# Attention scores from two fp32r parts on 48 stacked rows, two heads in one array, in place of three bf16 parts on 96 rows

## What was changed

Each projected value is split in two fp32r parts, held in four bytes each. A score is the sum of three part products on 48 rows. Two of a group's heads stand on rows 0 to 47, the other two on rows 64 to 111, so that a half of a unit is two matmuls on different rows of the array and in different PSUM banks. The split loses one ScalarE and one VectorE instruction per job; the stored parts take 8 bytes per value where they took 6. The bytes of a group's load are as before (96 rows, half as many elements of twice the size). The weighing matmuls have 17 columns instead of 32. Two groups of the cross output share the 32 rows of a strip, so its projection takes two matmuls per product of a tile where it took four.

```diff
-PARTS = 3
-ROWS = 6 * HD
-Q_PART = [0, 1, 2, 0, 1, 0]
-K_PART = [0, 0, 0, 1, 1, 2]
+PARTS = 2
+ROWS = 3 * HD
+Q_PART = [0, 0, 1]
+K_PART = [0, 1, 0]
+VD = HD + 1
...
 # act_split: the second instruction of a job goes
-                    a.copy(parts[:, i % 4, 1, 0:width], rest[:, i % 2, 0:width]).then_inc(sem("cut_mid"), 1)
...
 # dve_split
-                    v.scalar_tensor_tensor(rest[:, j % 2, 0:width], PS[:, j % 4, 0:width],
-                                           0.0 if bias is None else bias, parts[:, j % 4, 0, 0:width], ALU.add,
-                                           ALU.subtract).then_inc(sem("cut_rest"), 1)
...
-                    v.tensor_tensor(parts[:, i % 4, 2, 0:width], rest[:, i % 2, 0:width],
-                                    parts[:, i % 4, 1, 0:width], ALU.subtract).then_inc(sem("cut_lo"), 1)
+                v.scalar_tensor_tensor(parts[:, j % 4, 1, 0:width], PS[:, j % 4, 0:width],
+                                       0.0 if bias is None else bias, parts[:, j % 4, 0, 0:width].bitcast(F32),
+                                       ALU.add, ALU.subtract).then_inc(sem("cut_lo"), 1)
...
+        def rows_of(self, gh):
+            return slice(64 * (gh // 2), 64 * (gh // 2) + self.rows)
...
 # order: the keys of self attention, copied into the order of the heads
-            eng.tensor_copy(kx_s[0:ROWS, k].rearrange("p h (c r) -> p c h r", r=32),
-                            kraw[0:ROWS].rearrange("p c (h r) -> p c h r", r=32)).then_inc(self.s("ordered"), 1)
+            eng.tensor_copy(kx_s[:, k].rearrange("p h (c r) -> p c h r", r=32),
+                            kraw.rearrange("p c (h r) -> p c h r", r=32)).then_inc(self.s("ordered"), 1)
...
 # scores
-                for gh in (2 * half, 2 * half + 1):
-                    m = self.keys(j)
-                    mm = pe.matmul(PS[0:m, 2 * self.buffer(2 * lu + half) + gh % 2, :], self.k_tile(gl, gh, j), self.queries(gl, gh), start=True,
-                                   stop=True)
+                m = self.keys(j)
+                for h in range(2):
+                    gh = 2 * h + half
+                    mm = pe.matmul(PS[0:m, 2 * self.buffer(2 * lu + half) + h, :], self.k_tile(gl, gh, j),
+                                   self.queries(gl, gh), start=True, stop=True)
...
 # weigh
-                mm = pe.matmul(PS[32 * gh:32 * gh + 32, 6 + gl % 2, :], vg[0:m, gl % 2, j, gh, :],
+                mm = pe.matmul(PS[32 * gh:32 * gh + VD, 6 + gl % 2, :], vg[0:m, gl % 2, j, gh, :],
...
 # act
-                        a.activation(probs[0:m, lu % 2, 2 * half:2 * half + 2], PS[0:m, b0:b0 + 2, :],
+                        a.activation(probs[0:m, lu % 2, half:4:2], PS[0:m, b0:b0 + 2, :],
...
 # pe_out_cross
-            for hg in range(4):
-                mm = pe.matmul(PS[:, t % 4, 0:D], cT[:, 4 * b + hg, P * (t % 4):P * (t % 4) + P], wox[:, hg, :],
-                               start=hg == 0, stop=hg == 3)
+            for hp in range(2):
+                mm = pe.matmul(PS[:, t % 4, 0:D], cT[:, 2 * b + hp, P * (t % 4):P * (t % 4) + P], wox[:, hp, :],
+                               start=hp == 0, stop=hp == 1)
```

More of the change, by code:

```diff
@@ L32 @@
 XLAST = SK - (XT - 1) * P
-KB = 401
+KJ = 401
+KB = 402
 KB0 = [0, KB, 2 * KB, SK - KB]
@@ L73, in dram @@
         return nc.dram_tensor(name, shape, dt, kind="Internal").ap()
[L75 to L79, removed]
+    qk_self = dram("qk_self", (B, 2, PARTS, D, S), F32)
+    q_cross = dram("q_cross", (GROUPS, PARTS, 64, S), F32)
+    k_cross = dram("k_cross", (GROUPS, PARTS, 64, SKP), F32)
+    m_self = dram("m_self", (B, 2, HEADS, S // 2), F32)
+    m_cross = dram("m_cross", (GROUPS, 4, S), F32)
     x_slots = dram("x_slots", (SLOT_TILES * P, D), F32)
@@ L125, in build @@
     vself, o = arena.at(base, (TILES, 4, ST, HD))
[L126 to L129, removed]
+    kraw, o = arena.at(o, (HEADS, S // 2))
+    qx_s, o = arena.at(o, (2, HEADS, S // 2), F32R)
+    kx_s, o_s = arena.at(o, (2, 8, S), F32R)
     vcross, o = arena.at(base, (GROUPS, XT, 64))
     o_kx = o
[L133 to L136, removed]
+    kx_c, o = arena.at(o, (2, 2, SK + 1), F32R)
+    qx_c, o_c = arena.at(o, (2, 2, S), F32R)
+    ctx_sb, o = arena.at(o_kx, (2, KC, SK + 1))
+    parts, o_parts = arena.at(max(o, o_c, o_s - 4 * PARTS * S), (4, PARTS, S), F32R)
+    assert o_parts >= max(o_s, o_c)
+    o_p = o_parts
     probs, o = arena.at(o_p, (2, 4, S))
-    rest, _ = arena.at(o_p + 6 * S, (2, S))
     cxT, _ = arena.at(o_p, (2, KC, P))
-    vg, o = arena.at(o, (2, XT, 4, 32))
-    nmax, o = arena.at(o, (2, 16), BF16)
+    vg, o = arena.at(o, (2, XT, 4, VD))
+    nmax, o = arena.at(o, (2, 16), F32R)
     assert o <= WORDS
-    parts, _ = arena.at(o_p - 2 * PARTS * S, (4, PARTS, S), BF16)
     w13_in, _ = arena.at(base, (EXPERTS, KC, 2 * HID))
@@ L306, in pe_split @@
                     before(pe, it, j)
-                pe.wait_ge(sem("cut_rest"), it * len(jobs) + base + j + 1)
+                pe.wait_ge(sem("cut_lo"), it * len(jobs) + base + j + 1)
                 for c in range(KC):
@@ L315, in act_split @@
             jobs = plan(it)
[L316 to L327, removed]
-                    a.copy(parts[:, i % 4, 1, 0:width], rest[:, i % 2, 0:width]).then_inc(sem("cut_mid"), 1)
+            for j, (_, _, width, bias, _) in enumerate(jobs):
+                a.wait_ge(sem("cut_ps"), it * len(jobs) + base + j + 1)
+                a.wait_ge(sem(f"cut_sent{j % 4}"),
+                          it * (len(jobs) // 4 * LOT) + (base // 4 + j // 4 + 1) * LOT)
+                a.activation(parts[:, j % 4, 0, 0:width], PS[:, j % 4, 0:width], ACT.Identity,
+                             bias=0.0 if bias is None else bias).then_inc(sem("cut_hi"), 1)
@@ L330, in dve_split @@
     def dve_split(v, base, its, plan):
         if base == 0:
-            v.sem_inc(sem("cut_rest"), 4)
-            v.sem_inc(sem("cut_lo"), 2)
+            v.sem_inc(sem("cut_lo"), 4)
         with times(v, its) as it:
             jobs = plan(it)
[L337 to L341, removed]
-                    v.scalar_tensor_tensor(rest[:, j % 2, 0:width], PS[:, j % 4, 0:width],
-                                           0.0 if bias is None else bias, parts[:, j % 4, 0, 0:width], ALU.add,
-                                           ALU.subtract).then_inc(sem("cut_rest"), 1)
-                if j > 0:
-                    i, width = j - 1, jobs[j - 1][2]
-                    v.wait_ge(sem("cut_mid"), it * len(jobs) + base + i + 1)
-                    v.tensor_tensor(parts[:, i % 4, 2, 0:width], rest[:, i % 2, 0:width],
-                                    parts[:, i % 4, 1, 0:width], ALU.subtract).then_inc(sem("cut_lo"), 1)
+            for j, (_, _, width, bias, _) in enumerate(jobs):
+                v.wait_ge(sem("cut_hi"), it * len(jobs) + base + j + 1)
+                v.scalar_tensor_tensor(parts[:, j % 4, 1, 0:width], PS[:, j % 4, 0:width],
+                                       0.0 if bias is None else bias, parts[:, j % 4, 0, 0:width].bitcast(F32),
+                                       ALU.add, ALU.subtract).then_inc(sem("cut_lo"), 1)
@@ L357, in sp_split @@
             for j, (_, _, width, _, targets) in enumerate(jobs):
-                sp.wait_ge(sem("cut_lo"), it * len(jobs) + base + j + 3)
+                sp.wait_ge(sem("cut_lo"), it * len(jobs) + base + j + 5)
                 for p0, p1, dst in targets:
-                    sp.dma_start(dst, parts[p0:p1, j % 4, :, 0:width]).then_inc(sem(f"cut_sent{j % 4}"), 16)
+                    sp.dma_start(dst, parts[p0:p1, j % 4, :, 0:width].bitcast(F32)).then_inc(sem(f"cut_sent{j % 4}"), 16)
     def wait_sent(eng, jobs):
@@ L372, in plan_self @@
                 jobs.append((lambda c, w=w, half=half: wqk[:, w, c, half * P:half * P + P],
-                             lambda c: xT[:, c, ds(it * S, S)], S, bqk_sb[:, w, half:half + 1],
+                             lambda c: xT[:, c, ds(it * S, S)].rearrange("p (i h r) -> p h i r", i=ST, h=2), S,
+                             bqk_sb[:, w, half:half + 1],
                              [(0, 64, rows[0:64]), (64, P, rows[64:P])]))
@@ L395, in plan_k @@
             for half in range(KC):
-                for k0 in range(0, SK, KB):
-                    n = min(KB, SK - k0)
+                for k0 in range(0, SK, KJ):
+                    n = min(KJ, SK - k0)
                     jobs.append((lambda c, half=half: wx[:, 1, c, half * P:half * P + P],
@@ L443, in __init__ @@
             self.halves = 2 * self.per * self.tiles
-            self.steps = 4 if self.selfa else 6
-            self.dmas = (6 if self.selfa else 12) + shifted
+            self.steps = 4 if self.selfa else 5
+            self.dmas = (6 if self.selfa else 12) + 2 * shifted
         def s(self, name):
@@ L451, in keys @@
             return P if self.selfa or j < XT - 1 else XLAST
+        def rows_of(self, gh):
+            return slice(64 * (gh // 2), 64 * (gh // 2) + self.rows)
```

(80 more changed lines are left out.)

37 lines of the change are left out of this document (19 added, 18 removed).

## The program it belongs to

```python
x = x + self_attn(layernorm(x))           # 16 heads of 16; reshape(B*16, 512, 16) without a transpose
x = x + cross_attn(layernorm(x), ctx)     # 16 heads of 16, 512 queries, 1601 keys
x = x + moe(layernorm(x))                 # 8 experts, top 2, and a shared expert

# both attentions, for each batch and head:
scores = q @ k.T / sqrt(16)               # (512, 16) @ (16, keys)
out = softmax(scores) @ v                 # (512, keys) @ (keys, 16)
# then the heads side by side, times Wo (256, 256)
```

## Where the time went without the edit

| | |
|---|---|
| time, median of 3 runs | 1140.48 us (1138.37 to 1144.01) |
| span of the profiled execution | 1136.1 us |
| TensorE matmuls (PE), busy | 982.0 us, 86% |
| ScalarE (ACT), busy | 729.1 us, 64% |
| VectorE (DVE), busy | 381.4 us, 34% |
| chain that ended last | PE 55%, issue 15%, DMA 11%, DVE 7%, POOL 6%, ACT 3% |
| PE, ACT busy in 470 to 840 us (cross attention) | 361.7, 360.2 of 370 us, granted clock 1.00 |
| PE, ACT busy in 125 to 230 us (self attention) | 91.3, 87.0 of 105 us, granted clock 0.93 |

### Its profile

How to read it: one execution, slowest core, us unless ns; L and a number is a source line. 1 busy time by engine, 2 the same in 40 slices (tenths; PEclk the granted TensorE clock), 3 DMA queues, 4 the chain that set the end, 5 groups by cost and what they waited for, 6 DMA issues and landing times.

```text
span 1136.1 us, 17608 instructions
## 1 busy us (share of the span) xinstructions
PE 982.0 (86%) x5096; PEld 432.0 (38%) x5097; DVE 381.4 (34%) x871; ACT 729.1 (64%) x980; POOL 200.2 (18%) x219
## 2 busy tenths in 40 slices
PE   5891997795985978999999999999996896799994
PEld 3350221124743731222222222222224654588853
DVE  4832213224663141111111111111112675477743
ACT  3433996792344448999999999999991254333310
POOL 4300000022670110000000000000000047022365
PEclk9895998898997988999999999999998999799998
DMA  4599596944056376334344443333300472233234
GB/s 132 129 151 115 50 112 69 96 169 173 1 138 183 95 163 112 59 57 65 65 71 64 66 68 57 57 57 57 57 0 3 167 263 102 73 99 101 83 118 124
DMA packets 82706, 108.56 MB, mean 96 GB/s; under 512 B 9793, under 2 KB 69442, under 8 KB 82402
## 3 DMA queue, kind: packets, MB, share of 16 engines
q1 hardware_dynamic: 76242, 85.13, 40.6%
q0 software_dynamic: 6416, 22.87, 6.2%
HBM read 71.91 MB, written 36.05 MB: 95 GB/s over the span
## 4 chain that ended last, share of the span: by engine, by line
PE 55%; issue 15%; DMA 11%; DVE 7%; POOL 6%; ACT 3%; SPq 2%; POOLq 0%; ACTq 0%; DVEq 0%; PEldq 0%
PE psum L588 21%; PE psum L572 20%; DMA sb<-qk_self 6%; PE psum L854 4%; PE psum L309 4%; DMA k_cross<-sb 3%; PE psum L894 3%; POOL sb L1324 2%; POOL sb L960 2%; POOL x_slots L931 2%; SPq L490 2%; ACT sb L604 2%; DVE sb L348 1%; DVE sb L240 1%; PE psum L802 1%
## 5 line engine op out<-in xcount | busy, mean ns | idle before, releaser
L604 ACT ACTIVATE sb<-psum 128x1024 f32<-128x1024 f32 (+1 forms) x544 | 525.1, 1022 | 30.6 <-PE psum L572 24.5
L572 PE MATMUL psum<-sb,sb 96*128 96x512 bf16 (+1 forms) x1088 | 289.6, 388 | 32.5 <-DVE sb L430 23.8
L588 PE MATMUL psum<-sb,sb 128*32 128x512 f32 (+1 forms) x2176 | 293.2, 611 | 20.4 <-POOL sb L535 12.0
L572 PEld LDWEIGHTS psum<-sb,sb 96*128 96x128 bf16 (+1 forms) x1088 | 85.3, 99 | 328.5 <-ACT sb L604 223.1
L622 DVE STREAM_TRANSPOSE sb<-psum 128x512 f32<-128x512 f32 x32 | 22.9, 715 | 439.3 <-PE psum L588 439.3
L309 PE MATMUL psum<-sb,sb 128*128 (+2 forms) x224 | 94.0, 575 | 14.2 <-DVE sb L342 12.9
L588 PEld LDWEIGHTS psum<-sb,sb 128*32 128x32 f32 (+1 forms) x2176 | 43.1, 108 | 144.3 <-ACT sb L604 115.4
L1209 PE MATMUL psum<-sb,sb 128*128 x480 | 97.1, 351 | 0.9 <-DVE sb L1294 0.5
L1209 PEld LDWEIGHTS psum<-sb,sb 128*128 128x128 f32 x480 | 77.3, 192 | 13.8 <-issue 2.7
L537 POOL COPY sb<-sb 128x768 f32 x16 | 13.3, 830 | 378.9 <-DVE sb L622 378.9
L309 PEld LDWEIGHTS psum<-sb,sb 128*128 128x128 f32 x224 | 43.9, 201 | 62.3 <-issue 26.6
(11 more groups left out here) (139 smaller groups left out, 921.5 us busy)
## 6 DMA issues: line engine op xcount, KB each, us to landing
sb<-k_cross SPq DMA_DIRECT2D x90, 200.1 KB, 6.7
sb<-qk_self SPq DMA_DIRECT2D x54, 256.0 KB, 15.3
k_cross<-sb SPq DMA_DIRECT2D x48, 150.4 KB, 2.8
sb<-ctxT POOLq DMA_DIRECT2D x4, 1601.0 KB, 9.2
qk_self<-sb SPq DMA_DIRECT2D x32, 192.0 KB, 2.8
sb<-q_cross SPq DMA_DIRECT2D x90, 64.0 KB, 2.2
x_slots<-sb POOLq DMA_DIRECT2D x10, 512.0 KB, 7.0
sb<-x_slots SPq DMA_DIRECT2D x40, 128.0 KB, 2.0
```

The source lines that it names most:

```text
L572: mm = pe.matmul(PS[0:m, 2 * self.buffer(2 * lu + half) + gh % 2, :], self.k_tile(gl, gh, j), self.queries(gl, gh), start=True, stop=True)
L588: mm = pe.matmul(PS[32 * gh:32 * gh + 32, 6 + gl % 2, :], vg[0:m, gl % 2, j, gh, :], probs[0:m, lu % 2, gh, :], start=j == 0, stop=j == se ...
L604: a.activation(probs[0:m, lu % 2, 2 * half:2 * half + 2], PS[0:m, b0:b0 + 2, :], ACT.Exp, scale=SCALE).then_inc(self.s("exp"), 1)
```

## Measured

The kernel now needs 5.5% less time.

The kernel after the change takes 1076.47 us (median of 4 runs, 1074.08 to 1080.7) against 1139.42 us before. The ratio is 0.9448, with a 95% interval of 0.9419 to 0.9477: 63 us less.

What follows compares the result with a forecast made beforehand. TensorE set the pace in both attentions, with ScalarE the floor 0.09 us below. Terms 22 + 3 - 2 + 8 + 5 + 3 = 39 us gave 1101 us, range 1080 to 1128 us.

Steps and rivals of the forecast that it cites:

- the pace of ScalarE: Both attentions: seven exponentials in 6.62 us, about 0.93 us each, 1.87 us a unit, only 0.09 us below TensorE's 1.96.
- The main cause: Both attentions: two heads' fp32r score matmuls overlap, a unit's scores fall from 0.96 to about 0.55 us, and ScalarE takes over.
- The term for cross attention: Cross attention: 208 units times 0.09 us, about 19 us, plus a few at the group ends: 22 us gained.
- The term for the self split: Self split: TensorE needs 2.02 us per four-record job; 16 jobs lose the second VectorE step: 5 us gained.
- The output projection: Projection of the cross output: its 29.4 us on TensorE halve, VectorE's additions and statistics take over: 8 us gained.
- The small terms: Self attention gains 3 us, the ordering copy takes back 2 us, and the cross splits gain 3 us.
- larger ordering copy: Self attention: the larger ordering copy takes back 2 us of the gain.
- The cross splits: Cross splits: shorter chains, but a third more bytes stored: 3 us gained.
- The danger named for the other side: Attentions: heads do not overlap, scores take 1.08 us, 272 units lose 0.12 us each: 1160 us; slower by over 0.5%: 0.08.

## Review

### Why the prediction was right in direction and too small

The prediction was 1101 us with a range of 1080 to 1128; the kernel takes 1076.47 us, 3.5 us below the range. A gain of 39 us was forecast and 63 came. By the landmarks of the two chains the missing 24 us are: 6 in cross attention, 6 in the self split (the projection and split of self attention's Q and K), 7 in the cross splits and just before them, 4 in self attention, 1 in the output projection. Two terms failed and are traced to their fault below: the pace of ScalarE, from which cross attention's gain was taken, and the cost of the second VectorE step in the self split. Half of self attention's 4 us is an ordering copy that did not grow; the rest of it and the 7 us are not explained.

**The main cause was named rightly.** The scores of two heads, on rows 0 to 47 and 64 to 111, overlap in the array. Four scores span 0.73 us where the bf16 ones spanned 1.04 us, TensorE is no longer the limit, and ScalarE's exponentials are: a unit takes 1.835 us instead of 1.965. Cross attention, from the last store of the split to the first output projection, takes 411.4 us instead of 439.3. That 27.9 us is the largest part of the 63. It is the rows that do it: with all four scores of a unit on rows 0 to 47, the same matmuls spanned 1.22 us at a granted clock of 1.00, and the unit took 2.13 us, longer than in either kernel. The Trainium skill says the same of row groups ("TensorE: Matmul & The Clock Gate", Part 3 on packing small matmuls: matmuls at different tile positions run in the array at the same time); by that rule, this trace agrees. It also warns, in "TensorEngine Tiling (Array Packing)", PSUM Bottleneck, that tiling speeds up TensorE but not what empties PSUM; here ScalarE's exponentials, eleven in 10.16 us without a gap, are that limit.

**The term for cross attention was mis-sized.** The forecast took ScalarE's step from seven exponentials in 6.62 us, 0.93 us each, put the gain at 0.09 us per unit, and came to 22 us with the group ends. Once TensorE waits for it, ScalarE makes a unit in 1.835 us, 0.917 us for an exponential. A unit gains 1.965 - 1.835 = 0.13 us, and 208 units 27 us. The seven were a poor sample: in the single records they start 0.92, 0.90, 0.90, 0.90, 0.92 and 1.05 us apart, and 1.05 is no longer ScalarE's own step, as TensorE had become the limit again. The gain is a small difference of two near numbers, so that one step in the sample cost a third of it.

**The term for the self split failed in its mechanism.** The forecast gave 5 us for the second VectorE step, as work that TensorE no longer waits for. The stretch gave 11.1 us, and 9.6 of them are not that work. In the kernel before, one of those steps (0.68 us in the median) took 8.46 us because GpSimd was in a 9.27 us addition over SBUF; TensorE ran out of free PSUM banks, stood 5.05 us, and ran on at a granted clock of 0.85 in the next 18 us. With GpSimd's additions moved behind the split and nothing else changed, the kernel before took 1130.44 us (ratio 0.9917) and its first load started 9.6 us earlier. With one SBUF to SBUF step put back in the kernel after, it took 1089.41 us and the load started 12.5 us later; with a step of about the same length that reads PSUM, 1083.14 us and 3.0 us later. The 2.02 us per job that the forecast took as TensorE's pace was read in the stretch with the lower clock; the unbroken split needs 27.73 us for 16 jobs, 1.73 us each. The Trainium skill has the rule ("SBUF — State Buffer", Who interferes with whom): a VectorE instruction with two SBUF inputs contends with a GpSimd instruction that reads SBUF, and the later one is blocked until the first is through. The trace agrees for all four stuck steps (2.07 and 8.46 us in the kernel before, 5.33 and 8.43 us with the step put back), each of which ended about half a microsecond after GpSimd's addition, and for the PSUM readers, none of which was held up. The signs were in the trace of the kernel before: a group of VectorE instructions with a mean of 1066 ns whose median in the self split is 683 ns, and a single piece of 8.47 us in the chain.

**The output projection was nearly right.** 8 us were forecast for the halved projection; the stretch gave 9.2, and the packing alone in the kernel before gave 1129.49 us (ratio 0.9912). VectorE took over as foreseen.

**The small terms all erred the same way.** Self attention was given 3 us less 2 for a larger ordering copy, and saved 4.7; the copy did not grow at all (2.29 us for 128 x 4096 fp32, 2.29 before for 96 x 8192 bf16). The cross splits were given 3 and saved 7.2 up to the last store, though a third more bytes are stored; a further 2.5 us before them were not forecast. These are landmarks of single profiled executions, and they repeat only to 2 or 3 us: kernels with the same self attention as the one after took 175.4 to 178.1 us in it, those with that of the kernel before 179.4 to 181.8. Little of the 7.2 us is VectorE's second step: with VectorE's step doubled the cross splits' stretch took 129.3 us, with only the order of the heads changed 129.1, against 127.2 in the kernel after and 134.4 in the kernel before. What gives the rest was not tested.

**The danger named for the other side did not come about.** It was that the two heads do not overlap, 1160 us. Its price for serial scores, 0.27 us each, was close (0.29 measured). What it left out is the granted clock: in the run with serial scores it was 0.50 for most of both attentions, and the kernel took 1571.14 us.

### What to carry to other kernels

When two engines run within a few per cent of each other, take the pace of the one behind from steps in which it waits for nobody; the gain is the small difference of the two. Before pricing an instruction that a change removes, compare its mean with its median: one that is ten times too long is waiting for somebody, and then its removal, or a move of the other engine's long instruction, is worth more than its work. When small matmuls are to share the array, put heads on different rows in the same half, so that each pair that runs together completes something the next engine waits for: with the same rows but both heads of a half on the same rows the kernel took 1091.53 us instead of 1076.47.

### What the runs showed of the hardware that was not expected

With every score on rows 0 to 47, TensorE was busy 99.07 of 100 us and its granted clock was 0.52 (1.2 GHz for nearly all of it), while the same matmuls on two row groups ran at 1.00 (2.4 GHz) with TensorE busy 9.37 of 10 us, as did the bf16 ones on 96 rows. In that run the clock was at 1.00 from 224 to 251 us, and the unit then took 2.13 us; after TensorE had stood 1.99 us for GpSimd it fell to 0.50 again. So an engine that is busy without a gap can stand at half the clock here, and that cost far more (3.84 us a unit against 2.13) than the lost overlap did. Why the clock stayed low, and whether the number of rows in use decides it, was not tested.

Matmuls on different rows did not start in the order in which they were issued. With the halves formed the old way, the issue order is two heads on rows 0 to 47 and then two on rows 64 to 111, with the end of a half signalled by the second and the fourth. In the records the two that signal started last, 0.33 us behind the other two (532.062 and 532.078 against 531.729 and 531.736 us): the third of the queue began before the second.

A VectorE instruction that is stuck behind GpSimd is charged in the profile as busy time of VectorE (8.46 us for 0.68 us of work), not as a wait.
